# Reordering the products and copies of the second attention layer's steps

### What does this kernel compute?

```python
e = emb_table[ids]; att = e
for l in range(3):
    Q = (att @ Wq[l]).reshape(B, F, H, dh)
    K = (att @ Wk[l]).reshape(B, F, H, dh)
    V = (att @ Wv[l]).reshape(B, F, H, dh)
    scores = jnp.einsum('bfhd,bghd->bhfg', Q, K)
    probs = jax.nn.softmax(scores, axis=-1)
    out = jnp.einsum('bhfg,bghd->bfhd', probs, V).reshape(B, F, E)
    att = out + att
att_out = att.reshape(B, F * E) @ final_w
h = relu(e.reshape(B, F * E) @ W1 + b1); h = relu(h @ W2 + b2)
y = sigmoid(att_out + sigmoid(h @ W3 + b3))
```

### What was edited?

In steps with k % 3 == 1 (the second layer) the product with the values' weights for part 0 moves on TensorE from behind the scores to before them, right behind the first head's keys. ScalarE copies values part 0, first head's keys, second head's keys, and only then makes the exponentials, where it had copied the first head's keys and values part 0, made the exponentials and then copied the second head's keys. Two waits are moved for this: the product of the probabilities with the values no longer waits in the loop for `values_copied`, and the scores of second-layer steps (k % L == 1) now wait in the loop for `centred_done` of the step before.

```diff
@@ operands_ready(i, k)
                 pe.wait_ge(blocks_done[lay], count(i, k, BLOCK_DMAS))
-                pe.wait_ge(values_copied[lay], count(i, k))
+
+                if isinstance(i, int):
+                    pe.wait_ge(values_copied[lay], count(i, k))
@@ scores(i, k)
                 earlier = before(i, k)
-                if earlier and isinstance(i, int):
+                if earlier and (isinstance(i, int) or k % L == 1):
                     pe.wait_ge(centred_done[at(earlier[1])[0]], count(*earlier))
@@ tensor: step(i, k)
                     pe.wait_ge(low_done[lay], count(i, k))
                     keys_product(i, k, 0)
+                    values_product(i, k, 0)
@@
                 if there(i, k):
-                    if lay != LASTL and not late:
+                    if lay != LASTL and not late and not first:
                         values_product(i, k, 0)
                     keys_product(i, k, 1)
@@ scalar: step(i, k)
                 if first:
+                    copy_values(i, k, 0)
                     copy_keys(i, k, 0)
-                    copy_values(i, k, 0)
+                    copy_keys(i, k, 1)
                 if there(i1, k1):
                     exponentials(i1, k1)
@@
-                if there(i, k):
+                if there(i, k) and not first:
                     copy_keys(i, k, 1)
```

### What did one profiled run look like?

The page is one execution under the profiler, slowest core; times in us unless marked ns, Lnnn a source line. Parts: engine busy times, 40 slices in busy tenths (PEclk is TensorE's granted clock), DMA queues, the critical chain, the costliest instruction groups (busy, mean ns, idle before and its releaser), DMA issues.

```text
span 1193.2 us, 64917 instructions
## 1 busy us (share of the span) xinstructions
PE 1148.6 (96%) x28469; PEld 1042.0 (87%) x28469; DVE 904.2 (76%) x1693; ACT 890.4 (75%) x1459; POOL 424.6 (36%) x424
## 2 busy tenths in 40 slices
PE   5789999999999999999999999999999999999985
PEld 4688899999999999999999999999999999999974
DVE  2367777787887778788777888877788887778864
ACT  2567777877877787787778778878877887887753
POOL 6433424433433443343334334334433433442000
PEclk9899999999999999999999999999999999999988
DMA  3122212212221221222122122212212221221110
GB/s 81 48 52 51 59 45 53 59 46 53 57 55 46 53 59 44 54 58 55 46 53 58 45 53 59 53 48 53 57 46 53 59 53 48 53 57 44 29 27 10
DMA packets 42687, 60.67 MB, mean 51 GB/s; under 512 B 18432, under 2 KB 20120, under 8 KB 42652
## 3 DMA queue, kind: packets, MB, share of 16 engines
q1 hardware_dynamic: 30364, 34.96, 11.6%
q0 software_dynamic: 12288, 25.19, 8.3%
HBM read 26.53 MB, written 0.01 MB: 22 GB/s over the span
## 4 chain that ended last, share of the span: by engine, by line
PE 94%; DVE 2%; issue 1%; DMA 1%; SPq 1%; ACT 1%; ACTq 0%
PE keys_ps L472 36%; PE values_ps L497 20%; PE scores_ps L422 13%; PE out_ps L399 12%; PE out_ps L512 4%; PE values_ps L452 3%; PE out_ps L440 2%; PE values_ps L464 2%; SPq L320 1%; DMA blocks<-probsT 1%; DMA b_sb<-in_L_rec_b_dram 0%; DVE low L839 0%; PE keys_ps L573 0%; DVE probsT L858 0%; DVE input L823 0%
## 5 line engine op out<-in xcount | busy, mean ns | idle before, releaser
L352 POOL DMA_INDIRECT rows<-in_L_rec_emb_table_dram,ids_now x384 | 416.2, 1084 | 609.9 <-PE out_ps L512 510.1
L697 ACT COPY keys<-keys_ps 128x768 f32<-128x768 f32 x384 | 304.6, 803 | 102.0 <-PE keys_ps L472 82.5
L497 PE MATMUL values_ps<-wv_sb,input 128*128 128x128 f32 x2048 | 278.3, 279 | 2.3 <-ACT values L669 2.2
L497 PEld LDWEIGHTS values_ps<-wv_sb,input 128*128 128x128 f32 x2048 | 261.1, 192 | 8.0 <-ACT values L669 3.4
L472 PE MATMUL keys_ps<-high,mT_high 128*128 128x384 f32 x768 | 230.0, 381 | 12.1 <-DVE low L839 12.1
L472 PE MATMUL keys_ps<-high,mT_low 128*128 128x384 f32 x768 | 199.8, 342 | 0.0
L472 PE MATMUL keys_ps<-low,mT_high 128*128 128x384 f32 x768 | 199.2, 342 | 0.0
L714 ACT ACTIVATE probs<-centred 128x384 f32<-128x384 f32 x192 | 101.1, 527 | 119.4 <-DVE centred L814 119.4
L422 PEld LDWEIGHTS scores_ps<-keys,input 128*32 128x32 f32 x12288 | 157.2, 110 | 37.2 <-issue 17.9
L809 DVE TENSOR_REDUCE row_max<-scores_ps 128x16 f32<-128x384 f32 x192 | 106.7, 556 | 101.7 <-PE scores_ps L422 98.9
L839 DVE TENSOR_TENSOR low<-input,high 128x768 fp32r<-128x768 f32 x192 | 180.0, 938 | 3.4 <-ACT high L660 3.4
(11 more groups left out here) (90 smaller groups left out, 870.4 us busy)
## 6 DMA issues: line engine op xcount, KB each, us to landing
blocks<-probsT SPq DMA_DIRECT2D x512, 64.0 KB
rows<-in_L_rec_emb_table_dram,ids_now POOLq DMA_INDIRECT x384
w_sb<-in_L_rec_W_dram SPq DMA_DIRECT2D x1, 384.0 KB
x_int<-in_r_x_dram SPq DMA_DIRECT2D x1, 192.0 KB, 2.6
wq_sb<-in_L_rec_Wq_dram SPq DMA_DIRECT2D x1, 192.0 KB
wk_sb<-in_L_rec_Wk_dram SPq DMA_DIRECT2D x1, 192.0 KB
wv_sb<-in_L_rec_Wv_dram SPq DMA_DIRECT2D x1, 192.0 KB
cst<-consts_dram SPq DMA_DIRECT2D x1, 145.5 KB, 2.9
```

What stands on the lines that cost most here:

```text
L352: nc.gpsimd.indirect_dma_start(out=rows[:, s * GPS + k, :], out_offset=None, in_=emb_table, in_offset=bass.IndirectOffsetOnAxis(ap=ids_now ...
L497: last = nc.tensor.matmul(values_ps[:, (jt % TV) * E:(jt % TV + 1) * E], inputs[lay][:, p, jt * QB:(jt + 1) * QB, :].rearrange("p b f -> p ...
L697: copied = nc.scalar.copy(keys[:, h, :, :].rearrange("p b f -> p (b f)").rearrange("p (c n) -> p c n", c=2), keys_ps[:, h, :, 0:HALF])
```

### What were the times without the change?

| | before |
|---|---|
| median of 3 runs | 1193.29 us |
| the profiled execution's own time | 1194.98 us |
| its span in the profile | 1193.2 us |
| TensorE matmul busy | 1148.6 us, 96% |
| TensorE weight load busy | 1042.0 us, 87% |
| VectorE busy | 904.2 us, 76% |
| ScalarE busy | 890.4 us, 75% |
| GpSimd busy | 424.6 us, 36% |
| mean granted TensorE clock | 0.988 of full speed |
| TensorE's share of the chain that ended last | 94% |

### What happened to the run time?

The edit cost 2.6% of the run time.

The change makes the kernel slower: 1222.79 us median of 4 runs (1220.15 to 1223.29) against 1192.44 us for the kernel before in the same comparison (4 runs). The ratio is 1.0256, 95% interval 1.0227 to 1.0285. The loss is 30.4 us.

The account below looks back on a forecast made before the run. TensorE, busy 96% of the span, was taken to bound the kernel. A loss of 0.65 us in one half and zero in the other, over 32 iterations, adds about 21 us: 1214 us; predicted 1213 us, range 1194 to 1228.

Parts of the forecast that it names:

- TensorE bounds the kernel and its work stays the same, so only waits count: Whole kernel: TensorE is busy 96% of the span; only order moves, so the gain can only be small gaps.
- The late exponential delays VectorE, the next exponential and the copy of values part 0 in the first-layer step, and TensorE waits for it: Half without the dense product: exponential, row maximum and next exponential about 0.95 us late; TensorE waits about 0.9 us.
- a wait of 0.9: First-layer step, half without the dense product: TensorE waits about 0.9 us, with only about 0.25 us of slack.
- The sizes in that chain: Exponential from 655.27 to near 656.2, 0.95 us later; slack 0.25 us between values' copy and product; TensorE waits 0.9 us.
- The net of this half: Half without the dense product: 0.9 us of waiting against 0.25 us gained, a net loss of about 0.65 us.
- The other half comes out even: Half with the dense product: the keys' copy's 0.90 us wait absorbs nearly all; remaining cost about equals the 0.25 us gain.
- TensorE gains 0.25 us in each second-layer step: Second-layer step: second values product and next scores start about 0.25 us earlier, the second keys' copy no longer behind the exponential.
- The sum: Whole kernel: 0.65 us an iteration over 32 iterations adds about 21 us, giving 1214 us; predicted 1213 us.
- both halves losing: Case allowed for in the range 1194 to 1228 us: the half expected at net zero loses time too.

### Why was the prediction right, and where it missed?

**The main cause.** The kernel lost 30.4 us (1192.44 to 1222.79 us) because in second-layer steps the exponential was put behind the copy of the second head's keys on ScalarE. Shown by a run that made this move with TensorE's order left as before and with the two moved waits of the whole change: 1226.47 us, ratio 1.0264 (1.0247 to 1.0281), against 1.0256 (1.0227 to 1.0285) for the whole change, and the same 35.80 us an iteration against 34.83 before. With the move made in one half of the iteration alone, the kernel took 1215.53 us, and the other half was as long as before (17.73 and 17.71 us).

**TensorE bounds the kernel and its work stays the same, so only waits count: right.** Busy shares and the granted clock of 0.988 hardly moved; the loss is 0.97 us an iteration, nearly all of it new gaps.

**The late exponential delays VectorE, the next exponential and the copy of values part 0 in the first-layer step, and TensorE waits for it: right, in order and place.** The copy of values part 0 starts only when the keys' copy behind that exponential is done, and TensorE's second values product starts right behind it, 1.73 us after the second keys' product where it was 1.13, and the group itself takes 0.11 us longer after the wait. So 0.71 us, where a wait of 0.9 was forecast.

**The sizes in that chain: luck in part.** The forecast had the exponential 0.95 us later, as it let the second keys' copy start near 655.4 us. In the trace before the change that copy started at 655.76 us, and in the changed kernel it starts at the same distance from TensorE's work, as TensorE's keys for it are not done sooner. So the exponential behind it came 1.19 us later against the next scores' start. The forecast took nothing off for ScalarE's own slack between the exponential and the values' copy, which was 0.37 us. The 0.25 us between that copy and TensorE's product was read rightly: 0.21 us of it were used up. A delay of 0.95 us less a slack of 0.25 us is 0.70 us; the forecast's 0.9 holds only if TensorE came 0.25 us sooner and used the slack up, and it did not. The measured sum is 1.18 - 0.37 - 0.21 = 0.60, with 0.11 us for the longer group. The net of this half was forecast at 0.65 us, 0.9 less 0.25, and measured at 0.58 (17.12 to 17.70 us), 0.71 less 0.13: both terms were too large by about as much.

**The other half comes out even: wrong, and this is the term that made the sum too small.** It lost 0.39 us (17.71 to 18.10), 0.22 us of it ahead of the dense product and 0.16 us in the second-layer step (see the gain, below). The forecast had the late exponential cost no more there than a gain of 0.25 us, which didn't come. It looked at the keys' copy, which had room, and there it was right: values part 1 still starts 1.13 us behind the second keys in this half. It overlooked that the copy of values part 1 stands behind the same exponential, and that the dense product waits for this copy, since both use one bank. That product had no slack at all: its weight load starts 0.11 us behind the end of the copy in each iteration, before the change (639.37 and 639.48 us) as after it (648.97 and 649.08 us). So 0.22 us were lost in each iteration. With the exponential moved only in the half without the dense product the kernel took 1215.53 us and those 0.22 us were gone. The profile booked that gap as "issue".

**TensorE gains 0.25 us in each second-layer step: wrong.** The distance from the second keys' product to values part 1 was 1.13 to 1.15 us in these steps before and is 1.15 now; there was next to no wait to remove. From these values to the next scores it is 1.05 us before and after, as the second keys' copy, which those scores wait for, starts 0.20 us behind the start of values part 1 in both: it comes when TensorE's keys are done, and the exponential had hardly held it up. From the product of the probabilities with the values to those scores the step is 0.13 us shorter in one half (6.46 to 6.33) and 0.16 us longer in the other (6.30 to 6.45). With ScalarE's move and TensorE's old order an iteration has the same 35.80 us, in halves of 17.84 and 17.96 us instead of 17.70 and 18.10: TensorE's new order took 0.14 us off one half and put 0.14 us on the other. Why the two halves differ in this is not shown. Made without ScalarE's move, the exponential back ahead of the second keys' copy, it costs: 1219.96 us, ratio 1.0207 (1.0176 to 1.0238), as the scores then wait 0.36 and 0.66 us longer for the second keys' copy.

**The sum.** Forecast 0.65 us and zero, 21 us in all, with 1213 us as the likeliest and 1228 us as the upper bound; measured 0.58 and 0.39 us, 30 us in all. The sign and the mechanism of the one half held. The time lies in the range because the range allowed for both halves losing, and not because the other half's loss was foreseen.

**Two things side by side.** The costs of the two parts don't add up: a ratio of 1.0264 for ScalarE's part, 1.0207 for TensorE's, 1.0256 for both. A reading of the traces, not tested further: with both, the second keys' copy no longer waits for the exponential, so the price of TensorE's order at the scores doesn't arise, and ScalarE's price remains.

**What the change did right.** The waits for the values that it left out of TensorE's loop mattered more than they look: with them put back the changed kernel took 1249.11 us, ratio 1.045 (1.0405 to 1.0494), though no wait of TensorE on another engine grew to speak of. About 20 us of it came as three stalls of 4.0 to 4.1 us where the loop jumps back, with the slower work behind them; its turns without a stall were as long as the changed kernel's (medians of 17.69 and 18.10 us for the two halves).

### What carries over to other kernels?

Before an activation is put behind a copy, follow the whole loop of engines it feeds: exponential, VectorE's in-order list, next exponential, and each copy on ScalarE that stands behind either. Each of those copies that frees a bank or feeds a product is a place where the bounding engine can end up waiting, and slack has to be read at each of them, not at the first.

A gap booked as "issue" can be a wait: look for a copy that ends a fixed short time ahead of it in every iteration, here 0.11 us. If the same distance stands before a change, with no gap, then that product has no slack to give.

A reordering on the engine that bounds gains only where a wait is in the rows; measure distances between starts of groups before counting on a gain. And in a loop of thousands of instructions, compare variants only after looking for stalls at the loop's end, as a variant can carry one that has nothing to do with the order that is tested. The page's packets of the instruction queue tell at once: 29 in each kernel without such stalls, 47, 56 and 155 in those with 2, 3 and 14.

### What did the runs show of the hardware that was not expected?

Six tiny matmuls ahead of the loop, once, cost 67 us (1222.79 to 1289.7 us). TensorE stalled about 2.9 us with no engine to wait for at the first instructions of the loop, at every second turn; with slightly other sets and orders of waits in the loop, and no matmuls added, the stalls were 4.0 to 4.2 us long and came two or three times in a run, or never. The 14 stalls recorded with the added matmuls make 40.2 us of the 67; with the slower work around them, two turns take 4.9 us more (76.5 against 71.6 us), and that 14 times is the whole loss. So in these kernels the length and position of TensorE's instruction stream decide if the jump back is free.

The stalls go with fetches of instructions. The queue that the profile calls "instruction" has 29 packets in the kernel before, in the changed kernel and in each other one without these stalls, none of them between 200 and 1100 us of the span. It has 47 packets with two stalls, 56 with three and 155 with 14: nine more for each stall. In the kernel with ScalarE's move alone, which has two stalls, the first two packets of a burst start at 406.8 and 407.0 us and end at 408.9 and 408.7 us, and the stall lasts from 407.0 to 411.2 us. The Trainium skill, Runtime: NRT & Kernel Launch, Instruction fetch mechanics, says that a taken branch to a target outside of the window of two pages stalls until the target's page is fetched. The stalls at the loop's start agree with that. The size of the window does not agree: a turn is some 1800 instructions of TensorE (892 matmuls and as many weight loads), a stall brings nine packets of 16 KB, and without a stall the loop jumps back with none, so these kernels keep more than two pages' worth. Why the stalls come at every second turn in one kernel and 579 us apart in another stays open.

The clock can fall behind such a stall, so that it costs more than the gap itself. In the kernel with the waits for the values put back the granted clock was 0.76 for 5.5 us behind one of them, where it was 1.00 in the stretch before. At the end of each of the five stalls of 4.0 to 4.2 us the trace has TensorE go to 1.2 GHz for a while; behind the stall of 2.9 us at 574.4 us the clock stayed at 1.00 for the next 10 us.
